# Splitting the second expert matrix on TensorE and ScalarE, and turning the norm column on TensorE, in a cross-attention and expert-FFN kernel

## The chip, the cores and the metric

The kernel runs on one core of one Trainium2 chip. The metric is device time in microseconds (us) from one launch, lower is better. One execution was also taken by the hardware profiler; its rows are what this document reads.

## The reference

For 16 batches of 256 tokens of width 256, in float32:

```python
x = x + xattn(layernorm(x), ctx, ctx, w_q, w_k, w_v)      # one head, causal
x = x + ffn(layernorm(x))

def ffn(x):
    xn = x * rsqrt(mean(x * x) + 1e-6) * norm_w
    q = (xn @ w_q.T).reshape(b, t, 8, 2, 128)
    s1, i1 = top_k(q[..., 0, :] . keys[:, :, 0, :], 8)    # 64 keys a head and side
    s2, i2 = top_k(q[..., 1, :] . keys[:, :, 1, :], 8)
    fs, fi = top 8 of the 64 sums s1 + s2, and the expert number i1 * 64 + i2
    hidden = gelu(xn . expert_down[fi]) * relu(fs)
    return sum over the 8 heads and 8 picks of hidden * expert_up[fi]
```

`expert_down` and `expert_up` have 4096 rows of 256 each. The kernel computes all 4096 hidden values of every token as dense products, and multiplies by a matrix of scores that is zero where an expert was not picked.

## The kernel before

The five engines run instruction lists that are written out in full. A pass `it` takes batch `it` through attention and the key search (stage front), batch `it-1` through the pick of experts and the making of its score matrix (pick), and batch `it-2` through the dense products (dense, with a tail in the pass after). Each pass has 16 slots `k`; on each engine the order of the work within a slot is the order of the code, and semaphores join the engines. Passes 0 and 1 have no dense products; in them the kernel also prepares its weights. From pass 2 on all passes are alike.

**Loading.** SyncE (the queue SP) issues all loads, in the order of `block.sync`: attention weights, `x[0]`, `ctx[0]`, `x[1]` (`load_x(1)`, L341), `wv`, keys, `ffn_wq`, the norm weights as a column (`norm_col`, L347: 256 single floats, two on each partition), the norm weights as a row on every partition (`norm_row`), and then four pieces each of `expert_down` and `expert_up`, into `down_in` and `up_in`, the two halves of the buffer `s_all`.

**Keys (pass 0).** In slot 3 TensorE turns the key weights (L981, eight turns into banks 4 and 5), ScalarE copies them (L506), and after the attention output (L1137) TensorE multiplies them with `ffn_wq` (L988); ScalarE scales these products by `norm_col` (L515).

**Splitting weights in two float16 parts.** To keep near-float32 precision, the expert matrices are held as a high float16 part and a low float16 remainder. `expert_down` is scaled, turned by TensorE (`turn_down`, L1002), copied as the high part by ScalarE (`high_down`, L560), and its remainder made by VectorE (`low_down`, L670), in passes 0 and 1. `expert_up` needs no turn: in pass 1 ScalarE writes scale times matrix as the high part (L543, eight pieces, slots 3, 4, 6 and 7 by the table `UP_AT`), and VectorE makes the remainder, scale times matrix minus the high part (`low_up`, L586, eight pieces by the table `LOW_UP`: four in slot 5, two in slot 8, two in slot 9):

```python
LOW_UP = {5: (0, 1, 2, 3), 8: (4, 5), 9: (6, 7)}
nc.vector.scalar_tensor_tensor(up[:, tiles, 1, :], up_in[:, tiles], up_scale, up[:, tiles, 0, :],
                               ALU.mult, ALU.subtract).then_inc(up_lo_ready, 1)
```

The scale is computed by VectorE at the end of pass 0 (`expert_scales`).

**The rest of pass 1, VectorE's order.** Slot 4: `encode` and the last `low_down`; slot 5: four `low_up`; slot 6: `x1`, the attention output plus `x` (L895), which needs TensorE's L1137, itself behind the turned picks (L1058); slot 7: the norm of `x1`, and the first of eight `one_hot` groups (L823, L827, L832), one in each of slots 7 to 14; slot 9: the low part of the normed tokens (L919); slots 12 to 15: the top-8 search (L731 and L729). `one_hot(g)` waits until TensorE has used group g-2. TensorE multiplies each group into scores (L1072, 32 products, called S below), one in each of slots 8 to 15, ScalarE stores them (L476); slots 10 to 13 also have the key similarities (L1153) with a copy each by ScalarE (L411). Pass 2 begins on VectorE with L741.

Of the kernel before, what the change touches and what calls it, by code (L numbers as in the profile page):

```python
# [6 lines left out]
def cross_attention_and_expert_ffn(  # L7
# [29 lines left out]
    ALU = mybir.AluOpType  # L37
# [23 lines left out]
    UP_AT = {3: (0, 1), 4: (2, 3), 6: (4, 5), 7: (6, 7)}  # L61
    TURNED = 6
    LOW_DOWN = {(0, 13): 0, (0, 14): 1, (0, 15): 2, (1, 0): 3, (1, 1): 4, (1, 2): 5, (1, 3): 6, (1, 4): 7}
    LOW_UP = {5: (0, 1, 2, 3), 8: (4, 5), 9: (6, 7)}
# [19 lines left out]
    with es:  # L84
# [84 lines left out]
        norm_row = w_hi[:, 0].rearrange("p e t -> p (e t)").bitcast(F32)  # L169
        keys_raw = sims[:]  # L170
# [23 lines left out]
        norm_loaded = sem("norm_loaded")  # L194
        down_loaded = [sem(f"down_loaded{i}") for i in range(NCHUNK)]
# [24 lines left out]
        scales_ready = sem("scales_ready")  # L220
        up_hi_ready = sem("up_hi_ready")
        up_lo_ready = sem("up_lo_ready")
# [94 lines left out]

        def chunk(i):
            return slice(i * NE // NCHUNK, (i + 1) * NE // NCHUNK)
# [5 lines left out]
        def _(sp):  # L325
# [15 lines left out]
            load_x(1)  # L341
            weight(wv[:], halves(attn_wv), wv_loaded)
            kv = ffn_keys.rearrange("(g h) k s c -> (h k) s g c", h=2)
            for s in range(2):
                weight(keys_in[:, s], kv[:, s], keys_loaded)
            weight(ffn_wq_in, ffn_wq.rearrange("(g p) d -> p g d", p=P), keys_loaded)
            sp.dma_start(norm_col, norm_w.rearrange("(a p) -> p a", p=P),  # L347
                         allow_slow_non_contiguous=True).then_inc(keys_loaded, 16)
            weight(norm_row, norm_w.partition_broadcast(P), norm_loaded)
# [54 lines left out]
        def _(act):  # L404
# [22 lines left out]
            def body(it, stages):  # L427
                for k in range(SLOTS):
# [52 lines left out]
                    if "front" in stages:  # L481
# [13 lines left out]
                        if k == 3:  # L495
                            after(act, front_filled, (b - 1) * FILLS + 6)
                            for t, cols in ((0, slice(0, P)), (1, slice(P, 3 * P))):
                                act.wait_ge(max_ready, NT * (b + 1))
                                nc.scalar.activation(probs[:, cols], f_ps[0][:, cols], ACT.Exp, bias=neg_max[:, t : t + 1],  # L499
                                                     accum_out=row_sum[:, t : t + 1]).then_inc(probs_ready, 1)  # L500
                            filled(4)
                            copy(flat(v[:]), f_ps[1][:])
                            if isinstance(it, int) and it == 0:
                                act.wait_ge(keys_turned, 1)
                                for s in range(2):
                                    nc.scalar.activation(keys_t[:, s], bank[4 + s][:], ACT.Copy).then_inc(keys_t_ready, 1)  # L506
# [32 lines left out]
                    if it == 1 and k in UP_AT:  # L539
                        for i in UP_AT[k]:  # L540
                            tiles = slice(i * NE // NG, (i + 1) * NE // NG)
                            act.wait_ge(scales_ready, 1)
                            nc.scalar.activation(up[:, tiles, 0, :], up_in[:, tiles], ACT.Copy,  # L543
                                                 scale=up_scale).then_inc(up_hi_ready, 1)
# [22 lines left out]
        def _(dve):  # L567
# [14 lines left out]
            def low_up(i):  # L582

                tiles = slice(i * NE // NG, (i + 1) * NE // NG)
                dve.wait_ge(up_hi_ready, i + 1)
                nc.vector.scalar_tensor_tensor(up[:, tiles, 1, :], up_in[:, tiles], up_scale, up[:, tiles, 0, :],  # L586
                                               ALU.mult, ALU.subtract).then_inc(up_lo_ready, 1)

# [28 lines left out]
            def norm_scales():  # L617

                dve.wait_ge(norm_loaded, 16)
                dve.wait_ge(keys_loaded, 16 * 4)  # L620
                st.link(nc.vector.tensor_reduce(norm_exp, norm_row, X, ALU.max, apply_absolute_value=True))
                st.link(ts(norm_exp, norm_exp, 1e-30, None, ALU.max))
                power_of_two(norm_exp, norm_exp, st)
                st.link(ts(norm_exp, norm_exp, 2.0, None, ALU.mult))
                inverse(norm_scale[:, 0:1], norm_exp, st)
                st.link(ts(norm_scale, norm_col, norm_scale[:, 0:1], None, ALU.mult))
# [23 lines left out]
            def expert_scales():  # L650
# [5 lines left out]
                st.link(ts(up_scale, up_scale, FULL, None, ALU.mult))  # L656
                dve.sem_inc(scales_ready, 1)
# [192 lines left out]
            def body(it, stages):  # L850
# [4 lines left out]
                for k in range(SLOTS):  # L855
# [80 lines left out]
                    if it == 1 and k in LOW_UP:  # L936
                        for i in LOW_UP[k]:
                            low_up(i)
# [15 lines left out]
        def _(pe):  # L954
# [19 lines left out]
            def keys(k):  # L974


                if k == 3:
                    pe.wait_ge(keys_loaded, 16 * 4)
# [4 lines left out]
                if k == 5:  # L983
                    pe.wait_ge(keys_t_ready, 2)
                    for a in range(ND):
# [18 lines left out]

            def experts(it):

                if it == 1:
                    pe.wait_ge(down_lo_ready, NE * ND // 4)
                    pe.wait_ge(up_lo_ready, NG)
# [18 lines left out]
            def body(it, stages):  # L1028
                for k in range(SLOTS):
# [45 lines left out]
                    if "front" in stages:  # L1075
                        front(it, k)
                        if isinstance(it, int) and it == 0:
                            keys(k)
                    if lagged(stages, k, UP_LAG) and k < S_AT[0]:
                        product_with_up(it, k)  # L1080
# [104 lines left out]
```

## Time and profile before

| what | value |
|---|---|
| median of 3 runs | 1213.31 us |
| the three runs | 1211.32, 1216.95, 1213.31 us |
| the profiled execution's own time | 1211.85 us |
| its span, first to last instruction | 1210.0 us |
| mean granted TensorE clock | 0.971 of full |
| TensorE products busy | 1109.4 us (92%) |
| VectorE busy | 1050.9 us (87%) |
| ScalarE busy | 842.8 us (70%) |

The profile's page lists busy times, the span in 40 slices, and the chain of waits that ended last. PE is TensorE, PEld its weight loads, DVE VectorE, ACT ScalarE, POOL GpSimd, SP SyncE. L12 is line 12 of the kernel before. "issue" in the chain is time for which the profile shows no wait. The granted clock is the TensorE clock, 1.00 for 2.4 GHz and 0.50 for 1.2 GHz. A float32 product stands as two records in the counts.

### The profile page before, as it was taken

Reading aid. Unit: us, or ns where it says so; the run is one execution under the profiler, and the core shown is the slowest. Engines: PE = TensorE matmul, PEld = TensorE weight load, DVE = VectorE, ACT = ScalarE, POOL = GpSimd, SP = SyncE. Lnnn points to the kernel's source line nnn. Section 1 sums busy time; section 2 is a strip of 40 time slices with the busy share of each in tenths; the row PEclk is TensorE's granted clock in tenths of the full one; section 3 lists DMA queues with packets and bytes.
Section 4 is the critical chain, followed back from the end, with each engine's and each line's share of the span. In section 5 each row is a group of like instructions: output and inputs, shape, how many; then the busy total and the mean of one; then the engine's idle time right before and its main releaser. Section 6 shows DMA issues by size and latency. Waiting matters only on the chain.

```text
span 1210.0 us, 30564 instructions
## 1 busy us (share of the span) xinstructions
PE 1109.4 (92%) x11848; PEld 921.5 (76%) x11848; DVE 1050.9 (87%) x3880; ACT 842.8 (70%) x1664; POOL 4.5 (0%) x20
## 2 busy tenths in 40 slices
PE   4363599999999999999999999999999999998998
PEld 3242378888888888888888888888888888887886
DVE  1899989899898989899898989899898989899822
ACT  2264377777777777777777777777777767776765
POOL 1000000000000000000000000000000000000000
PEclk9776799999999999999999999999999999999999
DMA  9200000000000000000000000000001000000000
GB/s 344 95 1 18 1 19 2 19 11 11 18 2 28 2 28 2 19 11 20 10 2 27 2 27 2 19 10 19 11 1 28 2 19 2 10 2 11 2 11 9
DMA packets 18704, 26.46 MB, mean 22 GB/s; under 512 B 1280, under 2 KB 17536, under 8 KB 17536
## 3 DMA queue, kind: packets, MB, share of 16 engines
q1 hardware_dynamic: 18560, 24.52, 6.1%
q8 instruction: 93, 1.52, 0.5%
q14 instruction: 51, 0.42, 0.1%
HBM read 20.32 MB, written 4.19 MB: 20 GB/s over the span
## 4 chain that ended last, share of the span: by engine, by line
PE 66%; DVE 20%; ACT 7%; issue 6%; POOL 0%; DVEq 0%; ACTq 0%; POOLq 0%
PE bank L1040 21%; PE bank L1022 12%; PE bank L1072 9%; PE bank L1024 6%; PE bank L1153 6%; PE bank L1046 3%; DVE hot_a L823 3%; DVE hot_b L832 2%; PE bank L1110 2%; PE bank L1117 2%; PE bank L1137 2%; DVE top_at L729 2%; ACT bank L434 2%; PE bank L1091 1%; ACT L499 1%
## 5 line engine op out<-in xcount | busy, mean ns | idle before, releaser
L1040 PE MATMUL bank<-z,down_t 128*128 128x256 f16 x3072 | 378.9, 273 | 8.5 <-ACT w_lo L424 8.5
L1022 PE MATMUL bank<-up,w_hi 128*128 128x256 f16 x2048 | 349.2, 273 | 1.8 <-DVEq L866 1.8
L1040 PEld LDWEIGHTS bank<-z,down_t 128*128 128x128 f16 x3072 | 292.5, 98 | 65.4 <-ACT w_lo L424 20.5
L434 ACT ACTIVATE bank<-bank,gelu_scale 128x256 f32<-128x256 f32 x512 | 208.1, 444 | 174.1 <-PE bank L1040 171.8
L1024 PE MATMUL bank<-up,w_lo 128*128 128x256 f16 x1024 | 279.1, 273 | 0.0
L846 DVE TENSOR_TENSOR bank<-bank,s_all 128x512 f32<-128x512 f32 x256 | 177.4, 693 | 86.9 <-ACT bank L434 81.4
L1022 PEld LDWEIGHTS bank<-up,w_hi 128*128 128x128 f16 x2048 | 199.7, 98 | 49.5 <-issue 2.1
L476 ACT ACTIVATE s_all<-bank,s_scale 128x512 f32<-128x512 f32 x256 | 162.1, 684 | 82.2 <-PE bank L1072 81.2
L417 ACT ACTIVATE w_hi<-bank 128x512 f16<-128x512 f32 x256 | 155.1, 606 | 31.5 <-DVE bank L846 31.0
L1072 PE MATMUL bank<-hot_b,hot_a 128*128 128x64 f16 x4096 | 143.5, 194 | 27.1 <-DVE hot_b L832 24.9
L1072 PEld LDWEIGHTS bank<-hot_b,hot_a 128*128 128x128 f16 x4096 | 138.2, 99 | 36.6 <-DVE hot_b L832 34.1
L832 DVE TENSOR_TENSOR hot_b<-hot_j,weights_t 128x2048 f16<-128x2048 f16 x128 | 156.8, 1225 | 4.4
L823 DVE TENSOR_TENSOR hot_a<-codes_t,col 128x2048 f16<-128x2048 f16 x128 | 155.6, 1216 | 2.2 <-PE bank L1072 2.1
L424 ACT ACTIVATE w_lo<-bank 128x512 f16<-128x512 f32 x256 | 153.0, 598 | 1.0 <-PE bank L1046 1.0
L1153 PE MATMUL bank<-keys_q,z 128*128 128x512 f16 x384 | 96.3, 390 | 21.2 <-DVE z L919 21.2
L1024 PEld LDWEIGHTS bank<-up,w_lo 128*128 128x128 f16 x1024 | 100.2, 98 | 11.6
L1046 PE MATMUL bank<-w_hi,minus 128*128 128x512 f16 x256 | 97.2, 380 | 4.1 <-ACT w_hi L417 3.3
L729 DVE FIND_INDEX8 top_at<-top,sims 128x8 uint16<-128x64 f32 x512 | 100.1, 218 | 0.0
L1153 PEld LDWEIGHTS bank<-keys_q,z 128*128 128x128 f16 x384 | 34.2, 100 | 54.7 <-issue 25.5
L731 DVE MAX8 top<-sims 128x8 f32<-128x64 f32 x512 | 67.7, 209 | 0.2 <-ACT sims L411 0.2
L827 DVE TENSOR_TENSOR hot_j<-codes_t,col 128x512 f16<-128x512 f16 x128 | 53.4, 417 | 0.0
L755 DVE FIND_INDEX8 hot_j<-best,hot_a 128x8 uint16<-128x64 f32 x256 | 50.1, 221 | 0.0
(124 smaller groups left out, 1005.8 us busy)
## 6 DMA issues: line engine op xcount, KB each, us to landing
x_in<-in_x SPq DMA_DIRECT2D x16, 256.0 KB, 2.8
q_t<-in_ctx SPq DMA_DIRECT2D x16, 256.0 KB, 2.9
s_all<-in_L_ffn_expert_down SPq DMA_DIRECT2D x4, 1024.0 KB, 12.1
s_all<-in_L_ffn_expert_up SPq DMA_DIRECT2D x4, 1024.0 KB, 19.9
out_dram<-x SPq DMA_DIRECT2D x16, 256.0 KB, 2.2
up<-in_L_ffn_w_q SPq DMA_DIRECT2D x1, 2048.0 KB, 11.1
up<-in_L_ffn_keys SPq DMA_DIRECT2D x2, 256.0 KB, 6.1
up<-in_L_xattn_w_q SPq DMA_DIRECT2D x1, 256.0 KB, 3.0
```

The lines of the kernel that those rows point to most:

```text
L417: nc.scalar.activation(w_hi[:, n % WBUF].rearrange("p e t -> p (e t)"), h_ps[n % HBUF][:], ACT.Copy).then_inc(w_hi_ready, 1)
L424: nc.scalar.activation(w_lo[:, n % WBUF].rearrange("p e t -> p (e t)"), h_ps[n % HBUF][:], ACT.Copy).then_inc(w_lo_ready, 1)
L434: g = nc.scalar.activation(tile, tile, ACT.Gelu, scale=gelu_scale[:, 2 * k + e : 2 * k + e + 1])
L476: s = nc.scalar.activation(tiles[:, :, :, at : at + HG], s_ps[half][:].rearrange("p (n t j) -> p t j n", t=NT, n=HG), ACT.Copy, scale=s_sc ...
L823: hot.add(nc.vector.tensor_tensor(hot_a[:, g % 2].rearrange("p t (c e) -> p t c e", e=2), every(0, P), pairs(col[:]).unsqueeze(1).to_broad ...
L832: nc.vector.tensor_tensor(hot_b[:, g % 2].rearrange("p t q (z c) -> p t (q z) c", z=NT), hot_j[:].unsqueeze(2).to_broadcast(runs), weights ...
L846: nc.vector.tensor_tensor(tile, tile, s_all[:, of % 2, 2 * j : 2 * j + 2, :].rearrange("p e t -> p (e t)"), ALU.mult).then_inc(w_ready, 1)
L1022: mm(acc[t], w_hi[:, (n - UP_LAG) % WBUF, e, cols], up[:, 2 * j + e, part, :], start=(j == 0 and e == 0 and t == 0 and part == 0), stop=Fa ...
L1024: u = mm(acc[t], w_lo[:, (n - UP_LAG) % WBUF, e, cols], up[:, 2 * j + e, 0, :], start=False, stop=last, skip_group_check=True)
L1040: h = mm(h_ps[n % HBUF][:, e * NTOK : (e + 1) * NTOK], down_t[:, gp, a, j * P : (j + 1) * P], z16[:, (it + 1) % 3, zp, a, :], start=(e == ...
L1072: m = mm(o, hot_a[:, g % 2, i, :], hot_b[:, g % 2, i, part, :], start=(part == 0), stop=(part == 1))
L1153: m = mm(f_ps[c][:, :], z16[:, b % 3, zp, a, t * P : (t + 1) * P], keys_q[:, kp, a, c * BANK : (c + 1) * BANK], start=(j == 0), stop=(j == ...
```

## The change

1. **Norm column.** The load of `norm_col` (L347) is gone. In slot 3 of pass 0 TensorE turns the two halves of `norm_row` into bank 3, ahead of the keys' turns, and ScalarE copies the first column of each into `norm_col`, ahead of the keys' copies. Waits on it become waits on `norm_turned`.
2. **Load order.** `norm_row` is issued ahead of the keys, `x[1]` behind `ffn_wq`.
3. **Second expert matrix.** VectorE makes a 128x128 diagonal of `up_scale` (`ident_up`). TensorE multiplies 16 pairs of tiles of `up_in` by it (float32, 128x512, banks 0 to 3 in turn), ScalarE copies the high part out of PSUM, TensorE subtracts it in PSUM (float16 product with minus the identity), and ScalarE copies the remainder out. Two pairs a slot, from slot 5 to slot 12, with their second halves a slot later. L543 and L586 are gone, with the tables `UP_AT` and `LOW_UP`.

```diff
-            load_x(1)
             weight(wv[:], halves(attn_wv), wv_loaded)
+            weight(norm_row, norm_w.partition_broadcast(P), norm_loaded)
...
             weight(ffn_wq_in, ffn_wq.rearrange("(g p) d -> p g d", p=P), keys_loaded)
-            sp.dma_start(norm_col, norm_w.rearrange("(a p) -> p a", p=P),
-                         allow_slow_non_contiguous=True).then_inc(keys_loaded, 16)
-            weight(norm_row, norm_w.partition_broadcast(P), norm_loaded)
+            load_x(1)
...
                                 act.wait_ge(keys_turned, 1)
+                                nc.scalar.activation(
+                                    norm_col, bank[3][:, 0 : ND * P].rearrange("p (a t) -> p a t", t=P)[:, :, 0],
+                                    ACT.Copy).then_inc(norm_turned, 1)
...
+                        for u in pairs_at(k):
+                            act.wait_ge(up_copied, u + 1)
+                            nc.scalar.activation(up[:, 2 * u : 2 * u + 2, 0, :], pair_bank(u),
+                                                 ACT.Copy).then_inc(up_hi_ready, 1)
+                        for u in pairs_at(k - 1):
+                            act.wait_ge(up_left, u + 1)
+                            nc.scalar.activation(up[:, 2 * u : 2 * u + 2, 1, :], pair_bank(u),
+                                                 ACT.Copy).then_inc(up_lo_ready, 1)
...
                 st.link(ts(up_scale, up_scale, FULL, None, ALU.mult))
+                st.link(ts(ident_up, ident[:], up_scale, None, ALU.mult))
...
                 if k == 3:
-                    pe.wait_ge(keys_loaded, 16 * 4)
+                    pe.wait_ge(norm_loaded, 16)
+                    for a in range(ND):
+                        turn(bank[3][:, a * P : (a + 1) * P], norm_row[:, a * P : (a + 1) * P], ident[:])
+                    pe.wait_ge(keys_loaded, 16 * 3)
...
+            def split_up(k):
+                for u in pairs_at(k):
+                    if u == 0:
+                        pe.wait_ge(scales_ready, 1)
+                        pe.wait_ge(down_lo_ready, NE * ND // 4)
+                    after(pe, up_lo_ready, u - 3)
+                    mm(pair_bank(u), ident_up, up_in[:, 2 * u : 2 * u + 2, :], start=True, stop=False,
+                       skip_group_check=True).then_inc(up_copied, 1)
+                for u in pairs_at(k - 1):
+                    pe.wait_ge(up_hi_ready, u + 1)
+                    mm(pair_bank(u), minus16[:], up[:, 2 * u : 2 * u + 2, 0, :], start=False, stop=True,
+                       skip_group_check=True).then_inc(up_left, 1)
```

TensorE, pass 1, from the attention output of slot 5 to the scores of slot 8 and the turn behind them. In the kernel before (`hot_a` and `hot_b` are the one-hot groups, L1072 is S):

```order
L1137 MATMUL bank7<-ctx_t,normed 128x256 [waits copied]
L1137 MATMUL bank7<-ctx_t,normed 128x256 x2
L1072 MATMUL bank4<-hot_b,hot_a 128x64 [waits picks_t_ready,hot_ready]
L1072 MATMUL bank4<-hot_b,hot_a 128x64 x15
L1072 MATMUL bank5<-hot_b,hot_a 128x64 x16
L1091 MATMUL bank7<-ident,normed 128x128 [waits z_ready]
```

The same place in the changed kernel, as far as the start of S (`s_all` holds `up_in`, `w_hi` holds `ident_up`; L1163 is the attention output, L1096 is S):

```order
L1163 MATMUL bank7<-ctx_t,normed 128x256 x2
L1022 MATMUL bank0<-s_all,w_hi 128x512 [waits down_lo_ready,scales_ready]
L1022 MATMUL bank1<-s_all,w_hi 128x512
L1022 MATMUL bank2<-s_all,w_hi 128x512
L1022 MATMUL bank3<-s_all,w_hi 128x512
L1026 MATMUL bank0<-up,minus16 128x512 [waits up_hi_ready]
L1026 MATMUL bank1<-up,minus16 128x512 [waits up_hi_ready]
L1022 MATMUL bank0<-s_all,w_hi 128x512 [waits up_lo_ready]
L1022 MATMUL bank1<-s_all,w_hi 128x512 [waits up_lo_ready]
L1026 MATMUL bank2<-up,minus16 128x512 [waits up_hi_ready]
L1026 MATMUL bank3<-up,minus16 128x512 [waits up_hi_ready]
L1096 MATMUL bank4<-hot_b,hot_a 128x64 [waits picks_t_ready,hot_ready]
```

Before, S followed the attention output directly. Now six products and four subtractions lie between them, and in each later slot two products (up to slot 12) and two subtractions (up to slot 13) follow S and the similarities.

ScalarE, pass 1, slot 9 in the changed kernel (L419 copies the normed tokens, L484 stores scores, L553 writes the high part and L557 the remainder):

```order
L419 ACTIVATE z16<-bank7 128x512 [waits front_filled]
L484 ACTIVATE s_all<-bank4,s_scale 128x2x32x8 [waits s_filled]
L484 ACTIVATE s_all<-bank5,s_scale 128x2x32x8
L553 ACTIVATE up<-bank0 128x2x256 [waits up_copied]
L553 ACTIVATE up<-bank1 128x2x256 [waits up_copied]
L557 ACTIVATE up<-bank2 128x2x256 [waits up_left]
L557 ACTIVATE up<-bank3 128x2x256 [waits up_left]
```

Before, only the first three stood here. Four copies of 128x512 in a slot are new behind them, and the eight instructions of L543 in slots 3 to 7 are gone.

## Rows read from the trace of the kernel before

**Rows 1.** The page: its span, and the shares of the chain that ended last.

```profile
span 1210.0 us, 30564 instructions
PE 66%; DVE 20%; ACT 7%; issue 6%; POOL 0%; DVEq 0%; ACTq 0%; POOLq 0%
```

**Rows 2.** Chain of waits, pass 0: start us, us, engine, tile, line.

```profile
2.44 8.47 issue
...
28.69 0.89 PE bank L981 x8
29.60 1.08 ACT up L506 x2
...
31.12 1.58 PE bank L1137 x6
32.81 0.88 DVE x L895 x2
...
40.63 2.29 DVE w_lo L614
```

**Rows 3.** Timeline of ACT, pass 0: start us, us, instruction.

```profile
27.87 0.19 ACT L499 ACTIVATION_READ_ACCUMULATOR normed_t<-bank,neg_max 128x1 f32 x1
```

**Rows 4.** Timeline of SP's queue, the first 15 us: start us, us, line, transfer.

```profile
5.76 5.44 SPq L347 DMA_DIRECT2D w_lo<-in_L_ffn_norm_w  x1
...
12.00 1.85 SPq L327 DMA_DIRECT2D s_all<-in_L_ffn_expert_down  x4
```

**Rows 5.** Windows: stretch, PE, PEld, DVE, ACT, POOL busy, clock, DMA share, GB/s.

```profile
4.00:6.00 2.00, 0.00 (x0) 0.00 (x0) 0.00 (x0) 0.00 (x0) 0.00 (x0) 1.00 0.94 265
...
34.00:36.00 2.00, 2.00 (x20) 2.00 (x20) 1.56 (x8) 0.00 (x0) 0.00 (x0) 1.00 1.02 403
...
38.00:40.00 2.00, 2.00 (x20) 1.98 (x19) 1.79 (x9) 0.19 (x1) 0.00 (x0) 1.00 0.09 32
```

**Rows 6.** Chain of waits, pass 1 and the start of pass 2.

```profile
105.29 1.89 DVE up L586 x2
...
107.60 2.47 DVE up L586 x2
...
110.18 0.88 DVE x L895 x2
...
115.89 0.74 DVE normed L571 x2
...
122.08 2.39 DVE up L586 x2
...
127.80 2.39 DVE up L586 x2
...
155.39 1.24 DVE hot_a L741
...
171.49 1.48 PE bank L1040 x12
```

**Rows 7.** Timeline of PE: start us, us, instructions, idle before and its releaser.

```profile
95.68 1.95 PE L1125 MATMUL bank<-wv,ctx_t 128*128 128x256 f32 x8
...
104.24 2.88 PE L1137 MATMUL bank<-ctx_t,normed 128*128 128x256 f32 x6
...
119.41 1.89 PE L1072 MATMUL bank<-hot_b,hot_a 128*128 128x64 f16 x32 [12.29 <-DVE hot_b L832]
...
139.40 1.09 PE L1072 MATMUL bank<-hot_b,hot_a 128*128 128x64 f16 x32 [0.15 <-ACT s_all L476]
140.33 1.46 PE L1153 MATMUL bank<-keys_q,z 128*128 128x512 f16 x6
```

**Rows 8.** Groups by form of ACT, 95 to 160 us: busy us, mean ns.

```profile
L476 ACT ACTIVATE s_all<-bank,s_scale 128x512 f32<-128x512 f32 x16 | 10.1, 684 | 28.0 <-PE bank L1072 28.0
```

**Rows 9.** Windows of pass 1, columns as in rows 5.

```profile
108.00:111.00 3.00, 0.00 (x0) 0.00 (x0) 2.96 (x6) 2.46 (x3) 0.00 (x0) 0.50 0.00 0
...
138.00:141.00 3.00, 2.85 (x42) 1.67 (x41) 3.00 (x18) 2.32 (x4) 0.00 (x0) 1.00 0.02 5
```

More of the change, by code:

```diff
@@ L60, in cross_attention_and_expert_ffn @@
     UP_LAG = 3
-    UP_AT = {3: (0, 1), 4: (2, 3), 6: (4, 5), 7: (6, 7)}
+    UP_FROM = 5
     TURNED = 6
     LOW_DOWN = {(0, 13): 0, (0, 14): 1, (0, 15): 2, (1, 0): 3, (1, 1): 4, (1, 2): 5, (1, 3): 6, (1, 4): 7}
-    LOW_UP = {5: (0, 1, 2, 3), 8: (4, 5), 9: (6, 7)}
     HOT_AT = (7, 8, 9, 10, 11, 12, 13, 14)
@@ L169, in cross_attention_and_expert_ffn @@
         norm_row = w_hi[:, 0].rearrange("p e t -> p (e t)").bitcast(F32)
+        ident_up = w_hi[:, 1].rearrange("p e t -> p (e t)").bitcast(F32)[:, 0:P]
         keys_raw = sims[:]
@@ L194, in cross_attention_and_expert_ffn @@
         norm_loaded = sem("norm_loaded")
+        norm_turned = sem("norm_turned")
         down_loaded = [sem(f"down_loaded{i}") for i in range(NCHUNK)]
@@ L220, in cross_attention_and_expert_ffn @@
         scales_ready = sem("scales_ready")
+        up_copied = sem("up_copied")
         up_hi_ready = sem("up_hi_ready")
+        up_left = sem("up_left")
         up_lo_ready = sem("up_lo_ready")
@@ L316, in flat, with pairs_at, pair_bank @@
             return t.rearrange("p a d -> p (a d)")
+        def pairs_at(k):
+            return [u for u in (2 * (k - UP_FROM), 2 * (k - UP_FROM) + 1) if 0 <= u < NPAIR]
+        def pair_bank(u):
+            return bank[u % 4][:].rearrange("p (e d) -> p e d", d=D)
         def chunk(i):
@@ L538, in body @@
                         high_part(n - 1)
[L539 to L544, printed above, removed]
+                    if it == 1:
+                        for u in pairs_at(k):
[6 more added lines that the diff above has]
+                                                 ACT.Copy).then_inc(up_lo_ready, 1)
             def scale_down(q):
@@ L580, in inverse @@
                 steps.link(ts(o.bitcast(I32), i.bitcast(I32), -1.0, ONE_OVER, ALU.mult, ALU.add))
[L582 to L587, printed above, removed]
             def keys():
@@ L619, in norm_scales @@
                 dve.wait_ge(norm_loaded, 16)
-                dve.wait_ge(keys_loaded, 16 * 4)
+                dve.wait_ge(norm_turned, 1)
                 st.link(nc.vector.tensor_reduce(norm_exp, norm_row, X, ALU.max, apply_absolute_value=True))
@@ L935, in body @@
                         expert_scales()
-                    if it == 1 and k in LOW_UP:
-                        for i in LOW_UP[k]:
-                            low_up(i)
                 for name, steps, count, stage in (("pick", pick, C_PICK, "pick"),
@@ L984, in keys @@
                     pe.wait_ge(keys_t_ready, 2)
+                    pe.wait_ge(norm_turned, 1)
                     for a in range(ND):
@@ L1008, in experts @@
                     pe.wait_ge(down_lo_ready, NE * ND // 4)
-                    pe.wait_ge(up_lo_ready, NG)
+                    pe.wait_ge(up_lo_ready, NPAIR)
             def product_with_up(it, k):
@@ L1076, in body @@
                         front(it, k)
-                        if isinstance(it, int) and it == 0:
+                        if it == 0:
                             keys(k)
+                        if it == 1:
+                            split_up(k)
                     if lagged(stages, k, UP_LAG) and k < S_AT[0]:
```

## The prediction

> **What bounds the kernel now.** I read the page first: TensorE holds 66% of the chain that ended last, VectorE 20% [rows 1]. That is an average. From pass 2 on the kernel is TensorE's, and the change touches nothing there, so only the passes before it count. For those I read the chain in order of time. GpSimd's start comes first, with 8.47 us put down to "issue"; then TensorE and ScalarE alternate up to the attention output L1137, and at 32.81 us VectorE takes over with x1 [rows 2]. In pass 1 it holds the chain through L586, x1 and the search, up to L741 at 155.39 us, and only with L1040 at 171.49 us does the long TensorE part begin [rows 6]. So what VectorE loses before 155.39 us moves the end, if nothing else becomes late; what moves on TensorE and ScalarE counts only if they catch up with VectorE. The windows say how much room there is: from 108 to 111 us TensorE does nothing and its granted clock is 0.50; from 138 to 141 us it is busy 2.85 of 3 us, at 1.00 [rows 9].
>
> **The change, part by part.**
>
> *The loads.* The column transfer holds SP's queue for 5.44 us, and the first expert piece is issued at 12.00 us [rows 4]. Without it that comes about 5.4 us sooner. But the 16 DMA engines are at a share of 0.94 in the gap itself, at 1.02 at 34 to 36 us, and nearly quiet at 38 to 40 us [rows 5]: what was queued earlier covers the gap, and the bytes decide when the last piece lands. The first reader of an expert piece is L614 at 40.63 us, after that, and the chain comes to it from VectorE [rows 2]. Norm row and wv come in time or sooner, the chain comes to the keys' L981 from TensorE, and x[1], now behind the keys and `ffn_wq`, is first read after x1, at 33.7 us [rows 2]. I take 0. Ends: 0, and a gain of 5.44 if some load were awaited after all. The Trainium skill (DMA: Bandwidth & Descriptors, Rules for kernel authors) says that a strided last dimension becomes one descriptor per element and should be made contiguous. By that rule this part would pay by itself; the row of the transfer agrees that it is slow, the rows of the DMA share disagree that anyone waits.
>
> *The norm column on TensorE and ScalarE.* Two turns stand ahead of L981's eight, which take 0.89 us on the chain, 0.11 each [rows 2]: 0.22. A copy of 128x2 stands ahead of L506, and so ahead of the copy of the attention weights that L1137 needs. Its cost lies between 0 and 0.54 (half of L506's 1.08 for two of 128x512 [rows 2]); I take 0.2, near the 0.19 of the 128x1 instruction on ScalarE [rows 3]. Both lie on the chain: x1 of pass 0 comes 0.4 later, and all of VectorE's work behind it.
>
> *The diagonal `ident_up`.* One VectorE instruction of 128x128, on the chain between passes. Between 0 and 0.37 (one of the two 128x256 in 0.74 [rows 6]); I take 0.25. So VectorE comes to slot 5 of pass 1 at 105.29 + 0.7 = 106.0 us. Ends of this delay: 0.2 and 1.2.
>
> *L586 goes from VectorE.* The four pieces of slot 5 end at 107.60 + 2.47 = 110.07, so they take 4.78; the two later pairs take 2.39 each [rows 6]: 9.56 us, all on the chain. L543 goes from ScalarE, off the chain.
>
> *What is late next, at slot 5.* x1 needs L1137, which starts behind the turned picks of slot 4, at 104.24 + 0.7, and takes 2.88 at the low clock [rows 7]: it ends at 107.8. In pass 0 VectorE began 0.11 after it (31.12 + 1.58 against 32.81 [rows 2]). So x1 starts at 107.9, against 110.18 [rows 6]: 2.25 sooner, not the 4.1 that four pieces less 0.7 would give.
>
> *TensorE's new work.* No row shows a float32 product of 512 columns with this diagonal; four of 256 take 1.95 at the high clock (L1125), three take 2.88 at the low one (L1137) [rows 7], so one of 512 takes 0.98 or 1.92. L1137 in slot 5 and the first S (1.89), each after TensorE had idled, are at the slow pace; S at 139.40, with TensorE busy around it, takes 1.09 [rows 7], and its window has 1.00 [rows 9]. Now the products follow L1137 without a gap, so I take the first at 1.92 and the rest at 0.98. A subtraction is a float16 product of 512 columns: 1.46 / 6 = 0.24 [rows 7]. A copy by ScalarE takes 0.54 [rows 2].
> From 107.8: four products to 112.7, two subtractions to 113.2, the copy of the first remainder to 113.8, two products to 115.8, two subtractions to 116.3. S started at 119.41, as soon as the first group was made [rows 7]; the group moves with x1, so that S can start at 117.1. TensorE is ready 0.8 before it.
> From there a slot costs TensorE 1.09 (S), 1.96 and 0.48, with 1.46 for similarities from slot 10 on and 0.5 for four turns in slot 8: S of groups 0 to 3 end at 118.2, 122.3, 125.8 and 130.8. If neighbours overlap by the 0.16 that S and L1153 show (139.40 + 1.09 against 140.33 [rows 7]), six times, the last is 129.9. VectorE needs S of group 3 for group 5. A group takes 2.7 (from S at 119.41 to 122.08), a group and L919 3.3 (from 124.47 to 127.80), a norm 0.7 [rows 6, 7]: it comes to group 5 at 117.1 + 2.7 + 3.3 + 6.1 = 129.2. So it waits 0.7 to 1.6; I take 1.2. After that the search, 25.2 (130.19 to 155.39) less five groups and a norm, 11 in all, lies between the groups: with some 2 of it ahead of group 6 VectorE comes there at 135.6, and S of group 4 ends by 135.8. ScalarE has 1.37 for a score store [rows 8], 0.54 for a similarity and 2.16 for four copies, 4.1 of TensorE's 5.0 a slot.
>
> *The copies' engine.* ScalarE's copy of 512 columns is 0.54 [rows 2], VectorE's pass over them is 2.39 / 4 = 0.60 [rows 6]: no slower, so 5.0 a slot stays TensorE's and the sum is as below. The Trainium skill (ScalarE: Activation LUTs, Rules for kernel authors) has a rule against this edit: plain arithmetic belongs on VectorE, up to about three times faster than ScalarE in bf16. By that rule the copies would become the bound, as in the rival on ScalarE; the two rows disagree here, where the data are not bf16.
>
> **Sum.** 2.25 at x1, plus 4.78 for the two pairs, less 1.2 of new wait: 5.8 us sooner at L741. TensorE's last S ends near 146, ahead of L741, and the chain is off TensorE until 171.49, so all of it reaches the end. Against the profiled execution, 1211.85: 1206.0 us. The median of the runs shown, 1213.31, lies 1.46 above it; against that the forecast is **1207.5 us**, 0.48% less. The ends of the terms give gains from 4.5 to 7.3, that is 1206.0 to 1208.8. About 0.5%, 6.07 us, is what a measurement of this kernel can tell from no change, and the forecast lies just inside it.
>
> **The rivals.**
> *TensorE paces the split (0.10).* If in each of slots 10 to 12 TensorE waits for two copies by ScalarE, 1.1 a slot, 3.3 of the gain go: 2.5 remain, 1210.8 us. For it: products and copies hand four banks back and forth. Against it: the remainders needed were begun a slot earlier.
> *TensorE stays at the low clock: slower (0.04).* Place: slots 5 to 14. There products take 1.92, S 1.89, and by S's ratio of 1.73 similarities 2.5 and subtractions 0.42. S of groups 0, 1 and 2 then end at 123.5, 131.0 and 137.6; slots 10 to 12 cost 9.1 each, and the last S ends at 172, where L741 began at 155.39: 16.6 late, 1230 us. It decides once about a third of this work is at the low clock (last S at 146 all high, at 172 all low). For it: 0.50 there before [rows 9]. Against it: the clock rose there with TensorE less busy than it will be now.
> *ScalarE paces (0.02).* If a copy took three of VectorE's 0.60, 1.8, a slot would cost ScalarE 1.37 + 0.54 + 7.2 = 9.1, 4.1 more than TensorE's 5.0, in three slots 12.3: 6.5 slower, 1219.8 us. Against it: the 0.54.
> *The loads were awaited after all (0.05).* Then up to 5.44 more: 1202.1 us. For it: 8.47 us of issue at the start [rows 2], of which no row says what ends it. Against it: the full DMA share.
> *It does not reach the end (0.05).* If pass 2 gives the time back, the median stays at 1213.3. Against it: L741 is VectorE's, and pass 2 starts from it.
>
> **How the numbers follow.** The forecast has 0.74. The 6.07 cuts its gains, 4.5 to 7.3, a little above their middle: 0.35 faster, 0.39 the same. Faster: 0.35 + 0.05 = 0.40. Same: 0.39 + 0.10 + 0.05 = 0.54. Slower: 0.04 + 0.02 = 0.06. The range takes the forecast's ends, the first rival, and some 1 to 3 us by which the runs shown lie apart: 1203 to 1212.
>
> **What would show it.** Right: x1 of pass 1 directly behind the attention output at about 107.9 us; the first S at about 117.1 and 1.1 us long; after that one wait of VectorE in pass 1, about 1 us for S ahead of group 5; L741 near 149.6; the expert loads issued near 6.5 us and their first reader still near 41. Wrong: a granted clock of 0.50 between 110 and 140 us, VectorE waiting on S in every slot, ScalarE without gaps there, or a first TensorE instruction earlier or later than before.

## The result

The change brings the median from 1216.44 us (7 runs, 1211.32 to 1218.15) to **1209.56 us** (7 runs, 1206.86 to 1211.43): ratio 0.9952, 95% interval 0.993 to 0.9973. That is 5.8 us less by the ratio and 6.9 by the medians. The profiled execution of the changed kernel is its longest, 1211.43 us with a span of 1209.6, hardly less than the 1210.0 of before [rows 1]. So the two profiles can't be compared end to end; they have to be compared piece by piece. The chain that ended last, in order of time (start us, us, engine, tile, line; x1 is L903 now, L895 before, and the picks are moved in L749, L741 before):

```profile
2.44 10.92 issue
...
25.77 3.79 PE bank L1136 x8
...
33.76 0.22 PE bank L985 x2
...
34.89 0.17 ACT w_lo L513
35.06 0.98 ACT up L517 x2
...
38.17 0.88 DVE x L903 x2
...
88.17 0.30 DVE w_hi L585
...
110.23 2.68 PE bank L1163 x6
113.01 0.88 DVE x L903 x2
...
122.24 1.11 PE bank L1096 x32
...
153.72 1.24 DVE hot_a L749
...
169.81 1.48 PE bank L1064 x12
```

Read it against [rows 2, 6]. Up to x1 of pass 0 the change *loses* 5.36 us (38.17 against 32.81): GpSimd's "issue" is 2.45 longer, and the query product L1136 takes 3.79. From x1 of pass 0 to the picks it gains 7.03 (115.55 us against 122.58), so that the picks are 1.67 us sooner and pass 2's L1064 is 1.68 sooner (169.81 against 171.49). The stretch from the picks to the first reciprocal of pass 2 and the one from there to that of pass 15 are 19.1 and 879.4 to 879.5 us in both: what VectorE gains before the picks goes through the TensorE part whole. At the end the profiled execution loses again. Windows of TensorE in pass 16 (stretch, us, PE busy, granted clock, DMA share, GB/s) of the changed kernel:

```profile
1108.00:1112.00 4.00, 2.58 (x13) 0.59 0.19 66
```

The clock is at the lower level in part of it, and from the reciprocal of pass 15 to VectorE's last instruction it is 153.9 us, where the profile of before has 152.6. Whether the 2.45, the slow query product and this 1.3 belong to the change had to be settled by runs.

In the stretch that the change is about, VectorE (timeline: start us, us, instruction, idle before and its releaser) waits twice in the changed kernel:

```profile
113.01 0.88 DVE L903 SCALAR_TENSOR_TENSOR x<-bank,inv_sum,x_in 128x256 f32<-128x256 f32 x2 [1.86 <-PE bank L1163]
...
134.52 1.23 DVE L831 TENSOR_TENSOR hot_a<-codes_t,col 128x2048 f16<-128x2048 f16 x1 [0.18 <-PE bank L1096]
```

The first is the forecast wait for the attention output; the second, ahead of group 5, was forecast at 1.2. TensorE from the first S to the fourth, in the same kernel:

```profile
122.24 1.11 PE L1096 MATMUL bank<-hot_b,hot_a 128*128 128x64 f16 x32 [1.00 <-DVE hot_b L840]
123.18 1.96 PE L1022 MATMUL bank<-s_all,w_hi 128*128 128x512 f32 x4
124.98 0.59 PE L1026 MATMUL bank<-up,minus 128*128 128x512 f16 x2
125.41 0.60 PE L1117 MATMUL bank<-ident,normed 128*128 128x128 f32 x4
125.85 1.10 PE L1096 MATMUL bank<-hot_b,hot_a 128*128 128x64 f16 x32
126.78 1.96 PE L1022 MATMUL bank<-s_all,w_hi 128*128 128x512 f32 x4
128.58 0.59 PE L1026 MATMUL bank<-up,minus 128*128 128x512 f16 x2
129.01 1.10 PE L1096 MATMUL bank<-hot_b,hot_a 128*128 128x64 f16 x32
129.94 1.46 PE L1179 MATMUL bank<-keys_q,z 128*128 128x512 f16 x6
131.24 1.88 PE L1022 MATMUL bank<-s_all,w_hi 128*128 128x512 f32 x4
132.96 0.59 PE L1026 MATMUL bank<-up,minus 128*128 128x512 f16 x2
133.39 1.10 PE L1096 MATMUL bank<-hot_b,hot_a 128*128 128x64 f16 x32
```

The eleven durations ahead of the fourth S add up to 12.94 us, and the starts lie 11.15 apart: each neighbour begins some 0.16 before the one ahead of it is shown to end. Every S up to the seventh is at the upper clock (the granted clock is 1.00 from 120 to 148 us, and an S takes 1.1 us, where the first one took 1.89 before [rows 7]). SP's queue (start us, us, line, transfer):

```profile
4.78 0.51 SPq L337 DMA_DIRECT2D up<-in_L_ffn_w_q  x1
5.33 6.27 SPq L345 DMA_DIRECT2D x_in<-in_x  x1
11.65 2.13 SPq L337 DMA_DIRECT2D s_all<-in_L_ffn_expert_down  x4
```

A transfer that takes several us here keeps the queue from issuing the next one; that is called its hold. The column's transfer is gone, and the hold is still there: 6.27 us, now on the second x, an ordinary load. The experts are issued at 11.65 us, against 12.00 [rows 4].

### The profile page after: what moved, and what is told of

It is laid out like the page before. It is cut to its first block, busy times and chain, and to the rows that moved or that the text cites. A ratio compares the mean times of both kernels' runs of the same rounds, so it can differ in the third digit from the quotient of the medians.

```text
span 1209.6 us, 30683 instructions
## 1 busy us (share of the span) xinstructions
PE 1127.8 (93%) x11898; PEld 930.2 (77%) x11898; DVE 1042.2 (86%) x3873; ACT 850.7 (70%) x1689; POOL 4.5 (0%) x20
## 4 chain that ended last, share of the span: by engine, by line
PE 69%; DVE 17%; ACT 7%; issue 6%; POOL 0%; DVEq 0%; ACTq 0%; POOLq 0%
PE bank L1064 22%; PE bank L1046 13%; PE bank L1096 9%; PE bank L1048 6%; PE bank L1179 6%; PE bank L1070 3%; PE bank L1136 2%; DVE hot_a L831 2%; PE bank L1163 2%; DVE hot_b L840 2%; PE bank L1143 2%; ACT bank L442 2%; PE bank L1117 2%; DVE top_at L737 2%; ACT L507 1%
## 5 line engine op out<-in xcount | busy, mean ns | idle before, releaser
L1064 PE MATMUL bank<-z,down_t 128*128 128x256 f16 x3072 | 378.9, 273 | 8.5 <-ACT w_lo L432 8.5
L1064 PEld LDWEIGHTS bank<-z,down_t 128*128 128x128 f16 x3072 | 292.5, 98 | 65.3 <-ACT w_lo L432 20.5
L484 ACT ACTIVATE s_all<-bank,s_scale 128x512 f32<-128x512 f32 x256 | 162.3, 686 | 57.1 <-PE bank L1096 56.2
L1096 PEld LDWEIGHTS bank<-hot_b,hot_a 128*128 128x128 f16 x4096 | 135.6, 98 | 13.1 <-DVE hot_b L840 9.5
L1096 PE MATMUL bank<-hot_b,hot_a 128*128 128x64 f16 x4096 | 140.5, 193 | 5.0 <-DVE hot_b L840 3.3
```

Of the source, the lines that this page charges most:

```text
L484: s = nc.scalar.activation(tiles[:, :, :, at : at + HG], s_ps[half][:].rearrange("p (n t j) -> p t j n", t=NT, n=HG), ACT.Copy, scale=s_sc ...
L1064: h = mm(h_ps[n % HBUF][:, e * NTOK : (e + 1) * NTOK], down_t[:, gp, a, j * P : (j + 1) * P], z16[:, (it + 1) % 3, zp, a, :], start=(e == ...
L1096: m = mm(o, hot_a[:, g % 2, i, :], hot_b[:, g % 2, i, part, :], start=(part == 0), stop=(part == 1))
```

## The experiments

**Theory:** the change is worth what VectorE's stretch from x1 of pass 0 to the picks loses, plus a little for the norm column; what else differs between two profiles is chance. **Rivals:** the norm column and the loads bring the gain; the change itself delays the start; TensorE's or ScalarE's new work paces. The marks of all 14 profiles, in us, worked out from starts in the timelines (GpSimd's iota; the duration of the query product of pass 0; TensorE's first to x1 of pass 0; x1 of pass 0 to x1 of pass 1; that to the picks), and the times against the kernel before:

| run | iota | query product | to x1 (0) | to x1 (1) | to picks | median, ratio and interval |
|---|---|---|---|---|---|---|
| before | 10.91 | 1.99 | 19.74 | 77.37 | 45.21 | 1216.44 |
| ctl_before | 13.32 | 1.99 | 19.74 | 77.40 | 45.23 | 1214.20, one run |
| quiet_start | 11.38 | 3.78 | 24.10 | 77.41 | 45.23 | 1214.81, 0.9993 (0.9976 to 1.0009) |
| norm_only | 12.81 | 1.99 | 19.83 | 78.19 | 45.24 | 1216.33, 1.0013 (0.9996 to 1.003) |
| no_remainder | 10.77 | 3.78 | 24.44 | 74.45 | 40.46 | 1209.32, 0.9958 (0.9941 to 0.9975) |
| split_only | 12.81 | 1.99 | 19.41 | 75.46 | 42.42 | 1209.33, 0.995 (0.9934 to 0.9967) |
| after | 13.36 | 3.78 | 22.64 | 74.84 | 40.71 | 1209.56, 0.9952 (0.993 to 0.9973) |
| ctl_after | 12.22 | 1.99 | 20.03 | 74.77 | 40.71 | 1206.23, one run |
| after_again | 11.54 | 3.78 | 25.00 | 74.78 | 40.70 | 1210.41, 0.9951 (0.9934 to 0.9967) |
| x1_early | 11.25 | 3.78 | 24.99 | 74.76 | 40.71 | 1209.52, 0.9948 (0.9931 to 0.9966) |
| swap | 12.31 | 3.78 | 24.42 | 72.95 | 40.72 | 1208.80, 0.995 (0.9932 to 0.9968) |
| split_swap | 11.25 | 1.99 | 19.73 | 72.94 | 40.72 | 1205.17, 0.9915 (0.9893 to 0.9938) |
| product_twice | 12.29 | 1.99 | 19.79 | 75.39 | 49.92 | 1215.80, one run |
| copy_more | 10.49 | 1.99 | 20.01 | 74.78 | 41.97 | 1207.32, one run |

**One part at a time.** *split_only*: the changed kernel with the norm column's transfer, its readers' waits and the order of the loads as before. *norm_only*: the kernel before with these alone changed (in both, the hunks of the diff on `norm_col`, `norm_turned`, `norm_row` and `load_x(1)`).

> Only the split of the second expert matrix moves to TensorE and ScalarE; norm column and load order are as before. My theory: from x1 of pass 0 to L741's place (the start of pass 2 on VectorE) takes 115.5 us against 122.58 before, some 7.0 less, and all of it reaches the end: ratio 0.994. The x1 of pass 1 begins 0.1 behind the attention output, one wait of 0.2 to 0.5 ahead of group 5. GpSimd's first iota near 10.9 us. Rival (the later start in the changed kernel's profile, 13.36 us for the iota, comes with the split, as the program's code is longer): iota near 13.4 us here, ratio 0.996.

> Only the norm column on TensorE and the load order; the split is as before. My theory: x1 of pass 0 comes 0.4 later relative to TensorE's first instruction, nothing else changes: ratio 1.0003, and a difference of the start is chance. Rival (the new load order delays GpSimd's start): iota near 13.4 us, TensorE's first instruction near 15.5, 2.5 us lost: ratio 1.0024. For SP's queue: if the column transfer itself held it, the expert loads are issued near 6.5 us; if whatever stands behind the 2 MB load is held, they stay near 11.6 us.

The split alone has the ratio of the whole change, 0.995; the norm column alone has 1.0013, with 1 in its interval. So the split brings the gain, and the rival on loads and norm column falls. iota stands at 12.81 us in both, where neither theory nor rival had it. In norm_only the expert loads are issued at 12.01 us, so taking the column's transfer away did not free the queue. split_only missed its stretch: 115.5 us was expected from x1 of pass 0 to the picks, and it is 117.88. Of the difference, 1.7 lies between x1 of pass 1 and the picks, and the trace says why. Timeline of its TensorE, from the first S of pass 1:

```profile
119.08 1.13 PE L1090 MATMUL bank<-hot_b,hot_a 128*128 128x64 f16 x32 [2.23 <-DVE hot_b L838]
120.02 3.66 PE L1016 MATMUL bank<-s_all,w_hi 128*128 128x512 f32 x4
```

The pair of products behind S took 3.66 instead of 1.96, at the lower clock: the granted clock is 0.59 from 121 to 124 us. Timeline of its VectorE behind that:

```profile
125.81 0.69 DVE L925 SCALAR_TENSOR_TENSOR z<-bank,z 128x512 f16<-128x512 f32 x1 [1.33 <-ACT z L420]
133.06 1.22 DVE L829 TENSOR_TENSOR hot_a<-codes_t,col 128x2048 f16<-128x2048 f16 x1 [0.45 <-PE bank L1090]
```

VectorE waited 1.33 for ScalarE's copy of the normed tokens (`z`), itself behind TensorE, and 0.45 for S, where it waits 0.18 in the changed kernel. This is the rival "TensorE stays at the low clock" in one slot, with its price. (The other 0.7 lies ahead of x1 of pass 1. In split_only, product_twice and norm_only, whose 75.46, 75.39 and 78.19 are 0.6 to 0.8 above the other profiles with the same work there, the query product of pass 1 took 3.62; it took 3.18 in ctl_before and 2.55 in ctl_after.)

*no_remainder*: the kernel before without L586; the remainders are set to zero, so that nobody computes them.

```diff
-                    if it == 1 and k in LOW_UP:
-                        for i in LOW_UP[k]:
-                            low_up(i)
+            pool.wait_ge(scales_ready, 1)
+            for i in range(NG):
+                tiles = slice(i * NE // NG, (i + 1) * NE // NG)
+                nc.gpsimd.memset(up[:, tiles, 1, :], 0.0).then_inc(up_lo_ready, 1)
```

> The kernel before without VectorE's eight remainder passes; the remainder of the second expert matrix is set to zero by GpSimd, so its products add nothing. This is the most that moving those passes away can give. Expected: x1 of pass 1 begins 0.1 behind the attention output, 2.9 sooner, and the two pairs give 4.8: 7.7 less from x1 of pass 0 to the start of pass 2, ratio 0.9937. If the changed kernel's 7.0 less, corrected by the 0.4 of its own extra instruction, is near this, TensorE and ScalarE hide the split wholly. Rival (VectorE then waits for something else that the passes had covered): less than 6 us, ratio above 0.995.

With no remainder to make, the stretch from x1 of pass 0 is 114.91 us, against 115.5 in the changed kernel: TensorE's and ScalarE's whole new work costs 0.6 us at the picks, of which 0.30 is `ident_up` and 0.18 the wait for S. x1 of pass 1 has the same wait of 1.86 here, so that wait is not TensorE's new work. The stretch lost the 7.7 us that were expected (from 122.58 to 114.91), but the time did not follow: 0.9937 was expected, and 0.9958 (0.9941 to 0.9975) was measured, as the rival had it (above 0.995). The rival's cause isn't in the trace: VectorE has no wait in this stretch that ctl_before lacks, but that of 1.86. The profile has the slow query product; in how many of the 12 executions it was slow is not known, so these 2.5 us stay open. In time no_remainder and the changed kernel can't be told apart.

**What varies by itself.** *ctl_before*, *ctl_after* and *after_again* are the two kernels unchanged.

> The kernel before, unchanged, profiled once more. Theory 'the first 40 us vary by chance': GpSimd's iota, which stood at 10.91 us in the profile of the kernel before, stands anywhere between 10.8 and 13.4 us here, and TensorE's first transpose follows it by 2.1 to 2.2 us; the query product of pass 0 takes either 2.0 us or, at half clock, 3.8 us. Rival 'the order of the loads sets the start': iota stands at 10.9 us again, within 0.3 us. In both, the stretch from L741 to the reciprocal of pass 2 is 19.1 us and the one from there to the reciprocal of pass 15 is 879.5 us, and the group-5 wait and the first S product of pass 1 read as in the first profile (first S product at 1.9 us).

> The changed kernel, unchanged, profiled once more. Theory 'chance': the start of iota (13.36 us in its first profile), the query product of pass 0 (3.78 us there, half clock) and the end of the last pass (the clock fell to half at 1108 us there, a loss of 1.3 us) can each come out the other way, and the stretch from x1 of pass 0 (its subtraction-free twin is the scaling of x1) to the move of the picks after group 7 of pass 1 stays at 115.5 us within 2 us whatever they do. Rival 'the change causes them': iota at 13.4 us, the query product at 3.8 us, and the last DVE row at 154 us behind the reciprocal of pass 15, once more.

> The changed kernel, unchanged, timed on this chip beside the others. Its profile: the stretch from x1 of pass 0 to L741 is 115.5 us; iota anywhere from 10.8 to 13.4 us. Ratio 0.994 to 0.996.

Timeline of ctl_before, a row of GpSimd and one of TensorE:

```profile
13.32 0.24 POOL L384 IOTA col<- 128x128 f16 x1 [10.94 <-issue]
...
24.89 1.99 PE L1110 MATMUL bank<-normed_t,wqk 128*128 128x256 f32 x8 [0.74 <-ACT normed_t L411]
```

The same two of ctl_after:

```profile
12.22 0.24 POOL L392 IOTA col<- 128x128 f16 x1 [9.83 <-issue]
...
23.81 1.99 PE L1136 MATMUL bank<-normed_t,wqk 128*128 128x256 f32 x8 [0.74 <-ACT normed_t L419]
```

The kernel before can start at 13.3 us too, the changed one can have the query product at 1.99, and ctl_after ends 152.6 us behind the reciprocal of pass 15, without the loss in pass 16. "The change causes them" falls for the start and the end. The stretches after x1 of pass 0 repeat within 0.1 us (77.37 and 77.40, 45.21 and 45.23; 74.84, 74.77 and 74.78, 40.7 three times). The slow query product came in 4 of 8 profiles with the norm column on TensorE and in 2 of the 6 others; whether the change makes it likelier, these runs don't settle. With what follows it, it costs 2.6 to 5.0 us up to x1 (20.0 against 22.6 to 25.0). The windows there read a granted clock of 1.00 all the same, in the profiles with 3.78 as in those with 1.99. That it ran at the lower clock is thus argued from its length and not shown.

**Who holds SP's queue, and GpSimd's start.** *x1_early* is the changed kernel with the second x loaded ahead of wv again; *quiet_start* is the kernel before with one wait more.

```diff
+            load_x(1)
             weight(wv[:], halves(attn_wv), wv_loaded)
...
-            load_x(1)
```
```diff
+            sp.wait_ge(consts, 1)
             weight(ffn_wq_in, ffn_wq.rearrange("(g p) d -> p g d", p=P), keys_loaded)
```

> The changed kernel with the second x loaded where it stood before, ahead of wv; behind the 2 MB of ffn_wq stands now the first piece of expert_down. Theory 'the queue holds whatever stands behind the 2 MB transfer': that first piece shows the 5 to 7 us hold, and the second piece of expert_down is issued at 11 to 12.5 us as in both kernels so far. Rival 'the strided column and the second x each took a hold of their own' : no transfer of SP takes over 1.5 us, all expert pieces are issued by 9 us. Time: 1209 us, ratio 0.995 by both, since the expert weights are not awaited; the theory that the second x behind the weights costs something expects 0.5 to 2 us less than the changed kernel.

> The kernel before, with SP waiting for GpSimd's constants (iota and the identity made from it) ahead of the 2 MB of ffn_wq, so that half as many bytes are on their way while GpSimd starts. Theory 'the loads delay GpSimd's first instruction': iota comes 2 us or more sooner than 10.8 us, and the whole kernel gains as much, 1.5 to 4 us, unless the later expert weights are then awaited. Rival 'GpSimd's start has nothing to do with the loads': iota at 10.8 to 13.4 us; the loads that wait are issued 5 to 8 us later, ffn_wq lands 5 to 8 us later, the query product of pass 0 waits for it, and the time is the same or up to 5 us longer.

SP's queue in x1_early:

```profile
5.42 0.68 SPq L337 DMA_DIRECT2D up<-in_L_ffn_w_q  x1
6.14 7.71 SPq L337 DMA_DIRECT2D s_all<-in_L_ffn_expert_down  x4
13.89 1.86 SPq L337 DMA_DIRECT2D s_all<-in_L_ffn_expert_up  x4
```

And in quiet_start:

```profile
13.43 0.37 SPq L327 DMA_DIRECT2D up<-in_L_ffn_w_q  x1
13.84 2.18 SPq L348 DMA_DIRECT2D w_lo<-in_L_ffn_norm_w  x1
16.06 0.64 SPq L327 DMA_DIRECT2D w_hi<-in_L_ffn_norm_w  x1
```

With neither column nor second x behind the 2 MB of `ffn_wq`, the four pieces of expert_down take 7.71 instead of 2.13, and one of them alone 6.28: the hold stands on whatever comes next. And the strided column, behind the same 2 MB but with the DMA engines quiet ahead of it (a share of 0.01 and 0.00 from 10 to 14 us), takes 2.18 instead of 5.44. So most of its 5.44 was the queue and not the column. Over all profiles the hold on the strided column is 4.7 to 5.7 us (five) and on the plain second x 6.2 to 7.3 (seven). The time is the same in both runs, so the loads were nobody's wait. GpSimd's iota comes at 11.38 us in quiet_start, inside the 10.5 to 13.4 of the other profiles: the loads that were held back don't delay it. The loads ahead of them still moved there, at a share of 0.81 to 0.92 from 4 to 10 us, so whether those do was not tested, and what ends the "issue" stays open.

**How much room TensorE and ScalarE have.** In *product_twice* each product with `ident_up` is issued twice; in *copy_more* ScalarE copies each rounded pair once more, into the place of its remainder.

```diff
+                    mm(pair_bank(u), ident_up, up_in[:, 2 * u : 2 * u + 2, :], start=True, stop=False,
+                       skip_group_check=True)
```
```diff
+                            nc.scalar.activation(up[:, 2 * u : 2 * u + 2, 1, :], pair_bank(u),
+                                                 ACT.Copy)
```

> The changed kernel with each of the 16 float32 products of the split issued twice (the second overwrites the first, so the values are the same): 0.94 us more of TensorE for each, 1.9 us in each of slots 5 to 12. Theory 'TensorE has next to no room there': VectorE waited 0.18 us for S ahead of group 5, and TensorE's slot is 4.38 us, so all that is added in slots 8 to 12 shows: the stretch from x1 of pass 0 to L741 grows from 115.5 us by 6 to 10 us, with waits of VectorE for S ahead of groups 5 and 6 or for sims. Rival 'VectorE paces with room to spare on TensorE': the stretch grows by less than 2 us.

> The changed kernel with one more copy of 128x512 by ScalarE for each of the 16 pairs (the rounded product also into the place of the remainder, which the later copy overwrites): 0.6 us each, 1.2 us in each of slots 5 to 12. ScalarE's slot holds 2 score stores of 0.70, one similarity of 0.60 and four copies of 0.60, 4.4 us, beside TensorE's 4.38 us. Theory 'ScalarE and TensorE are level, so ScalarE paces at once': the stretch from x1 of pass 0 to L741 grows from 115.5 us by 3 to 6 us. Rival 'ScalarE has room': it grows by less than 1 us.

product_twice: 125.31 us from x1 of pass 0 to the picks, 9.8 more, 0.6 of it by the query product of pass 1. VectorE (timeline) now waits ahead of five of the eight groups, and for the copy of the normed tokens:

```profile
128.32 0.69 DVE L927 SCALAR_TENSOR_TENSOR z<-bank,z 128x512 f16<-128x512 f32 x1 [2.79 <-ACT z L419]
...
139.00 1.23 DVE L831 TENSOR_TENSOR hot_a<-codes_t,col 128x2048 f16<-128x2048 f16 x1 [3.27 <-PE bank L1098]
145.09 1.23 DVE L831 TENSOR_TENSOR hot_a<-codes_t,col 128x2048 f16<-128x2048 f16 x1 [1.24 <-PE bank L1098]
```

The rival "TensorE paces" was thus not far: TensorE has next to no room in these slots. copy_more: 116.75 us, only 1.3 more, between the two expectations; "level" was wrong. Timeline of ScalarE in copy_more:

```profile
118.97 0.60 ACT L553 ACTIVATE up<-bank 128x512 f16<-128x512 f32 x1
119.45 0.61 ACT L555 ACTIVATE up<-bank 128x512 f16<-128x512 f32 x1
119.92 0.62 ACT L553 ACTIVATE up<-bank 128x512 f16<-128x512 f32 x1
```

A copy *takes* 0.60, but one *starts* every 0.48: the mean of an instruction overstates ScalarE's slot. Later in the same stretch the copies are shown with up to 1.01 us each (at 138.30), and still start every 0.48. By starts it is some 3.6 us in the changed kernel (1.2 for two score stores, 0.48 for a similarity, 1.9 for four copies), 0.8 below TensorE's 4.38; two more copies make it 4.57, 0.2 above.

**A version without the wait of 1.86.** *swap* is the changed kernel with L1163 of pass 1 issued ahead of the turn of the picks, against that wait; *split_swap* is split_only with the same edit.

```diff
+                    if it == 1 and k == TURN_AT:
+                        front(it, k)
                     if "pick" in stages:
...
                     if "front" in stages:
-                        front(it, k)
+                        if not (it == 1 and k == TURN_AT):
+                            front(it, k)
```

> The changed kernel with the attention output of pass 1 issued ahead of the turned picks on TensorE. My theory: x1's 1.86 us wait in pass 1 is the wait that took the place of the removed work; the output is then done before VectorE asks, x1 begins right behind the last low_down, 1.9 sooner than in the changed kernel, some 0.3 of it given back at group 5: 1.6 us more gain, 8.5 to 8.7 less from x1 of pass 0 to the start of pass 2, ratio 0.994 or less. Rival (TensorE paces the split once VectorE is earlier): VectorE waits 1.5 us or more for S ahead of groups 3 to 6, and nothing is gained over the changed kernel.

> The split of expert_up alone (norm column and loads as in the kernel before), with the attention output of pass 1 issued on TensorE ahead of the turn of the picks, as in the run 'swap'. Theory 'what counts is VectorE's stretch from x1 of pass 0 to L741, and every other difference between runs is chance': x1 of pass 0 comes 0.4 us sooner behind TensorE's first transpose than with the norm column on TensorE, the stretch to L741 is 113.7 us (115.5 in the changed kernel, less the wait of 1.86 for the attention output), so 2.3 us less than the changed kernel: ratio to it 0.998, to the kernel before 0.9926, about 1207 us. Rival 'the wait of 1.86 comes back at the first S': the stretch is 115 to 115.5 us, since TensorE's products still stand in the way of S, and the time is within 0.5 us of the changed kernel.

The stretch to the picks is 113.67 and 113.66 us, 1.8 below the changed kernel's: the wait is gone and does not come back at the first S. In swap's time this doesn't show: 0.994 or less was expected, and 0.995 (0.9932 to 0.9968) was measured, the ratio of the changed kernel. TensorE in split_swap:

```profile
106.12 5.11 PE L1016 MATMUL bank<-s_all,w_hi 128*128 128x512 f32 x8 [1.20 <-DVE down_t L676]
...
115.31 1.11 PE L1092 MATMUL bank<-hot_b,hot_a 128*128 128x64 f16 x32 [0.49 <-DVE hot_b L838]
```

split_swap took 1205.17 us, 0.9915 (0.9893 to 0.9938, which holds the expected 0.9926), 5.2 us below after_again on the same chip. Its trace accounts for 2.1 of that (1.8 here, 0.3 for the norm column). The rest may be luck with the query product, which was fast in its profile and slow in those of swap and after_again; six runs don't show it.

## Why the prediction came out as it did

Forecast were 5.8 us less, at a sum that holds one step wrong by 1 us and others by less. By profiles with the fast query product the change is worth 6.8: 0.28 later at x1 of pass 0, 2.6 sooner from there to x1 of pass 1, 4.5 sooner from there to the picks. The executions ctl_before and ctl_after, both with the fast product, are 7.97 us apart, of which 1.10 is the earlier start of TensorE's first instruction (14.38 against 15.48); 6.87 are left. The measured 5.8 (3.3 to 8.5) does not tell 5.8 from 6.8, so that it equals the forecast to the tenth is luck. The time of 1207.5 us was reckoned from three runs of the kernel before, 1213.31; seven have a median of 1216.44, and 1209.56 came out, inside the range. The ends were added up wrongly: a delay of 0.2 to 1.2 and a wait of 0.7 to 1.6 give gains from 4.9 to 6.8, not from 4.5 to 7.3, and the three runs lie 2.0 to 5.6 us apart, not 1 to 3.

- *Which stretch sets the end*: right. All that the picks gain arrives (1.67 at L749, 1.68 at L1064), and split_only has the whole ratio.
- *x1 of pass 1 behind the attention output, 2.25 sooner, after 0.4 later at x1 of pass 0*: right. 2.65 less from x1 to x1 were forecast, 2.60 measured (77.38 to 74.78), with the wait of 1.86 in the row.
- *The wait ahead of group 5, 1.2 us*: this step failed; it is 0.18. VectorE came there 21.3 us after x1, as forecast (from 113.01 to 134.34). The last S it needs ended at 21.5, not at 22.0 to 22.9: I let neighbours overlap six times, and the rows show eleven overlaps of 0.16 from the first S to the fourth. The five more are 0.8 us; 0.4 of that is taken back, as the durations themselves add up to 14.04 with the fourth S and not to 13.64. This one term is the 1 us by which the sum is short.
- *The norm column, 0.4*: mis-sized. From the query product to the attention output L1163 it is 8.92 us in ctl_after and 8.64 in ctl_before: 0.28 (8.92 again in norm_only, 8.64 in split_only). The two turns are the 0.22; the copy takes 0.17, but the next one starts 0.07 after the copy's own start. `ident_up` is 0.30, not 0.25.
- *The loads, 0*: right in the sum, wrong in the reading. I took the 5.44 for the column's own and had the expert loads issued near 6.5 us; they are issued at 11.65. The Trainium skill (DMA: Bandwidth & Descriptors, Rules for kernel authors) says that a strided last dimension becomes one descriptor per element. Here a plain load of 256 KB at the same place is held 6.27 us, so the row that I saw as agreeing with that rule did not show it.
- *The copies' engine*: right in that ScalarE does not pace. It starts a copy of 512 columns every 0.48 us, and its slot is 3.6 us rather than my 4.1. Setting the rows against the page's rule was a weak reading. The Trainium skill (ScalarE: Activation LUTs, Rules for kernel authors) puts plain arithmetic on VectorE, as up to about three times faster in bf16 for operations with a single source. The 0.60 of VectorE [rows 6] is a float32 pass with two sources, so no run here sets the two engines to the same work.
- *TensorE's clock*: it was at the upper level from the first S to the seventh, as forecast, and S took 1.1. The four products ahead took 4.96 us, with a granted clock of 0.50 from 111 to 114 us and 0.76 from 114 to 117, where 4.9 were forecast. split_only shows that a fall in one slot is enough for 1.7 us.
- *Absolute times*: x1 at 107.9 and the first S at 117.1 were forecast, 113.01 and 122.24 read; the distance, 9.2, is the same. In ctl_after they are at 109.18 and 118.41, the picks at 149.89 (forecast 149.6). I had named a first TensorE instruction at another time as a sign of error; it moves by itself.

## What to carry to other kernels

Work taken off the engine that holds the chain counts until that engine meets the next one; so add up the new engine's slot by *starts*, not by durations, since neighbours overlap and a few tenths decide whether a wait appears. Before reading a loss or gain out of two profiles, profile each kernel again unchanged and compare stretches between marks: here the end-to-end difference of two profiles was 0.4 us, the stretch that mattered 7.03. A long row in a DMA queue belongs to its place as much as to its transfer: put another transfer there before blaming the first.

## What was not expected of the hardware

GpSimd's iota, the first work behind the memsets, starts anywhere between 10.5 and 13.4 us of the span in 14 profiles, and holding back `ffn_wq` (2 MB) and the loads behind it (quiet_start, 11.38) does not move it out of that. The same query product takes 1.99 or 3.78 us in profiles of one kernel (ctl_after, after), behind the same instructions and, but for the turns just ahead of it, of the same lengths. The hold of SP's queue moved from a strided transfer of 1 KB to a plain one of 256 KB and then to one of 1 MB, and stayed at 4.7 to 7.3 us in the 13 profiles other than quiet_start.
